# A mixture-of-experts layer: a gather issued in front of an add, a subtraction moved to VectorE, and a routing stage in another order

## The chip, the cores and the metric

The kernel runs on one core of a Trainium2 chip. The core has five engines that run at the same time, each through its own list of instructions: TensorE (PE, matrix products, with its weight loads shown apart as PEld), VectorE (DVE), ScalarE (ACT), GpSimd (POOL) and SyncE (SP, which here only issues transfers). They wait for each other on semaphores. Sixteen DMA engines move data between the large memory and the on-chip memory; SP and POOL put transfers on two different queues of theirs. The metric is the device time of one execution in microseconds (us).

## The reference, cut to what matters

One transformer layer on x of shape (2, 1024, 512), so T = 2048 tokens of 512 numbers:

```python
h = layernorm(x) * (1 + ca) + sa
x = x + ga * attention(h)               # causal, 16 heads of 32
h = layernorm(x) * (1 + cb) + sb
x = x + gb * ffn(h)

# ffn(h): 64 experts of 512 x 352, each token goes to 6 of them, at most 128 tokens each
scores = softmax(h @ gate_w.T)
topk_w, topk_idx = top_k(scores, 6)
...                                     # a token keeps its place among its expert's first 128, or is dropped
d = (silu(buf @ w_gate) * (buf @ w_up)) @ w_down          # for every expert
y = sum over a token's experts of topk_w * d
y = y + (silu(h @ sh_gate.T) * (h @ sh_up.T)) @ sh_down.T  # shared, hidden width 704
```

All inputs and the result are float32.

## The kernel before

It has four parts one after the other: modulation and first layer norm, attention, the **routing stage** (here from about 612 us of the trace), and the **expert stage** (from about 821 us to the end). The change touches the last two.

**Routing stage.** Four groups (`it` = 0 to 3) of 512 tokens, GT = 4 tiles of 128. For each group PE makes the attention's output projection (`output_projection`, L1115 in the trace), ACT reads it out with bias and gate into `yT` (`keep_y`, L1279), PE turns it token-wise (`turn_y`, L1128), DVE adds it to x, takes the layer norm's statistics and makes `h2` (`normalize`, L1359 to L1378), PE turns `h2` (`turn_h`, L1137), ACT copies it (L1294), PE makes the router's logits (`logits`, L1149), DVE picks six experts per token (`pick`, L1386 to L1411; one softmax step of it is on ACT, L1296), PE counts positions (`positions`, L1159 to L1164), and DVE works out each token's slot (`place`, L1420 to L1442). POOL then scatters the group's tokens into a table of slots (`scatter`, L1069: 24 indirect transfers). The projection uses four banks of PSUM in the order 2, 3, 1, 0; banks 1 and 0 are also those of logits and positions. Beside this the shared expert's weights, in two halves, are split into a rounded part (ACT, `round_shared`, L1269) and a rest (POOL, `split_shared`, L1061: three subtractions per half), written `sh_hi` and `sh_lo`.

In each engine's list the order is written out by hand. PE before: projection 0, `turn_y` 0, then per group projection it+1, `turn_h` it, `logits` it, `turn_y` it+1, `positions` it. DVE: `normalize` 0, then per group `pick` it, `normalize` it+1, `place` it. POOL: rest of half 0, scatter 0, rest of half 1, scatters 1 and 2, the gathers of the first four items, scatter 3.

**Expert stage.** A list of NI = 80 items: 64 routed ones (one expert, up to 128 tokens) and 16 shared ones (128 tokens each through the shared expert, in two halves). Four shared items come first, three last, the other nine stand between the routed ones, about one in seven. For item m POOL gathers its rows into one of XB = 4 buffers `xe` (`gather`, L943), PE turns them (`turn_rows`, L1187, which stands in the middle of the item before), then come gate and up products (`half`, L1198 routed, L1203 shared), the turn of the hidden rows (L1217) and the down product (`down`, L1238, done one item later). Two items later DVE weighs the result into one of AB = 4 buffers `dsc` (`weigh`, L1501 and L1506 routed, L1493 shared), and POOL adds it to the output in memory with an indirect transfer (L1092). SP loads the experts' weights into three buffers (`load_weights`, L931 to L934; 2112 KB each): expert e is loaded when PE and DVE have read expert e-3 for the last time.

POOL's list in the expert stage is, per item m: wait until `dsc` of m is written (`d_out`) and the add of m-1 has landed (`added`), add m, wait until `xe` of item m has been turned (`xt_mm`), gather m+4.

Of the kernel before, what the change touches and what calls it, by code (L numbers as in the profile page):

```python
# [22 lines left out]
P = 128  # L23
F32 = mybir.dt.float32
# [58 lines left out]
def build(nc, x, wqkv, bqkv, wo, bo, gatew, wgu, wd, shgu, shd, c, wmod, out):  # L83
# [9 lines left out]
    with ExitStack() as ctx:  # L93
# [792 lines left out]
        OUT_ORDER = (2, 3, 1, 0)  # L886
# [117 lines left out]
        with nc.Block() as block:  # L1004
# [52 lines left out]
            def _(pool):  # L1057
                def split_shared(q):
                    for n, (rows, cols) in enumerate(PIECES_OF_W):
                        pool.wait_ge(sh_hi, q * len(PIECES_OF_W) + n + 1)  # L1060
                        nc.gpsimd.tensor_tensor(sh_parts[q][1][0:rows, cols], wbuf[0][0:rows, cols],  # L1061
                                                sh_parts[q][0][0:rows, cols].bitcast(F32), ALU.subtract)\
                            .then_inc(sh_lo, 1)

# [9 lines left out]
                split_shared(0)  # L1074
                scatter(0)
                split_shared(1)
                for it in range(1, NGRP - 1):
                    scatter(it)
# [23 lines left out]
            def _(pe):  # L1102
                def output_projection(it):
                    if it >= NGRP:
                        return
                    pe.wait_ge(oT_in[it % 2], (it // 2 + 1) * 16)
                    for n, j in enumerate(OUT_ORDER):
                        if it:
                            pe.wait_ge(y_out, (it - 1) * KD + n + 1)
                        if j == 1:  # L1110
                            wait_for(pe, r_sub, it - 1)
                        elif j == 0:
                            wait_for(pe, pos_read, it - 1)
                        for k in range(KD):
                            last = nc.tensor.matmul(psum[:, j, :], woT[:, k, j * P:(j + 1) * P],  # L1115
                                                    oT[:, it % 2 * KD + k, :], start=(k == 0), stop=(k == KD - 1))
                        last.then_inc(y_mm, 1)

                def turn_y(it):
# [4 lines left out]
                    if it:  # L1124
                        pe.wait_ge(h2t_out, it * KD)
# [6 lines left out]
                def turn_h(it):  # L1132
                    pe.wait_ge(x1_done, it * GT + GT)
# [7 lines left out]
                def logits(it):  # L1141
# [3 lines left out]
                    if it + 1 < NGRP:  # L1145
                        pe.wait_ge(y_out, (it + 1) * KD + 3)
# [6 lines left out]
                def positions(it):  # L1153

                    pe.wait_ge(pick_ready, it + 1)
                    if it + 1 < NGRP:
                        pe.wait_ge(y_out, (it + 1) * KD + 4)
# [107 lines left out]
            def _(act):  # L1265
# [5 lines left out]
                def keep_y(it):  # L1271
# [5 lines left out]
                    for n, j in enumerate(OUT_ORDER):  # L1277
                        act.wait_ge(y_mm, it * KD + n + 1)
                        nc.scalar.activation(yT[:, j, :], psum[:, j, :], ACT.Identity, bias=boga[:, j, b:b + 1],  # L1279
                                             scale=modT[:, GA, j, b:b + 1]).then_inc(y_out, 1)  # L1280

                act.wait_ge(bg_ready, 1)
                keep_y(0)
                for it in range(NGRP):
                    if it < HALVES:
                        round_shared(it)
                    act.wait_ge(l2_var, it + 1)
                    nc.scalar.activation(std3, var3, ACT.Sqrt).then_inc(l2_std, 1)
                    keep_y(it + 1)
# [51 lines left out]
            def _(dve):  # L1341
# [9 lines left out]
                def normalize(it):  # L1351
                    if it >= NGRP:
                        return
                    b = it // HB
# [11 lines left out]
                    nc.vector.tensor_scalar(var3, mv3[:, :, 1], EPS, None, ALU.add).then_inc(l2_var, 1)  # L1366
                    dve.wait_ge(l2_std, it + 1)
# [221 lines left out]
```

## Time and profile before

| | |
|---|---|
| median of three executions | 1741.62 us (1738.82 to 1743.51) |
| the profiled execution's own time | 1742.04 us |
| its span in the trace | 1740.3 us |
| PE busy | 1428.6 us, 82% |
| DVE, ACT, POOL busy | 839.7, 602.1, 398.7 us |
| routing stage, 612 to 821 us | PE busy 113.5, DVE 117.8 of 209 us, granted PE clock 0.71 |
| expert stage, 870 to 1683 us | PE busy 656.4 of 813 us, granted PE clock 0.90, DMA engines busy 0.69 |

The profiled execution lies 0.4 us above the median of the three, so its rows may stand for them. Line numbers (L1187) are those of the kernel before. In a row of the trace a time in brackets is how long the engine stood idle before the instruction, with what ended that wait. The granted PE clock is a share of its full 2.4 GHz; 0.5 is its lower level, 1.2 GHz.

### The profile page before, as it was taken

Reading aid. Unit: us, or ns where it says so; the run is one execution under the profiler, and the core shown is the slowest. Engines: PE = TensorE matmul, PEld = TensorE weight load, DVE = VectorE, ACT = ScalarE, POOL = GpSimd, SP = SyncE. Lnnn points to the kernel's source line nnn. Section 1 sums busy time; section 2 is a strip of 40 time slices with the busy share of each in tenths; the row PEclk is TensorE's granted clock in tenths of the full one; section 3 lists DMA queues with packets and bytes.
Section 4 is the critical chain, followed back from the end, with each engine's and each line's share of the span. In section 5 each row is a group of like instructions: output and inputs, shape, how many; then the busy total and the mean of one; then the engine's idle time right before and its main releaser. Section 6 shows DMA issues by size and latency. Waiting matters only on the chain.

```text
span 1740.3 us, 25422 instructions
## 1 busy us (share of the span) xinstructions
PE 1428.6 (82%) x8884; PEld 998.0 (57%) x8884; DVE 839.7 (48%) x1663; ACT 602.1 (35%) x1315; POOL 398.7 (23%) x338
## 2 busy tenths in 40 slices
PE   6699989989999977552986878787797879787897
PEld 3256656656566634342964665566574647564666
DVE  5256646656656726763243343344443434343442
ACT  3155646646656722120122222121222222222221
POOL 0011010110110020757522222223222222122221
PEclk9899999999999987765998999899998989898999
DMA  7541332422422065043166676766766676667742
GB/s 266 134 98 56 74 86 57 98 64 80 98 62 62 2 234 193 10 140 124 27 186 213 197 234 207 223 197 206 245 198 208 190 242 203 222 189 219 242 105 37
DMA packets 83432, 257.88 MB, mean 148 GB/s; under 512 B 14176, under 2 KB 14560, under 8 KB 73952
## 3 DMA queue, kind: packets, MB, share of 16 engines
q1 hardware_dynamic: 61840, 212.77, 36.8%
q0 software_dynamic: 21456, 43.35, 12.8%
q8 instruction: 78, 1.28, 0.3%
q14 instruction: 58, 0.48, 0.1%
HBM read 186.99 MB, written 33.98 MB: 127 GB/s over the span
## 4 chain that ended last, share of the span: by engine, by line
PE 32%; DMA 14%; DVE 9%; issue 4%; POOL 4%; ACT 1%; POOLq 0%; DVEq 0%; ACTq 0%; SPq 0%
DMA xe<-h_dram,slot_tok 13%; PE psum L1198 13%; PE psum L1238 8%; PE psum L1203 6%; POOL out L1092 3%; PE psum L1187 2%; PE psum L1115 1%; DVE arena L1501 1%; POOL slot_dram L1069 1%; PE psum L1149 1%; ACT guT_hi L1319 1%; DVE x_mod L1374 1%; DVE arena L1506 1%; DVE arena L1378 1%; PE psum L1217 1%
## 5 line engine op out<-in xcount | busy, mean ns | idle before, releaser
L1198 PE MATMUL psum<-wbuf,arena 128*128 128x352 f32 x1024 | 362.6, 502 | 0.0
L1092 POOL DMA_INDIRECT out<-arena,slot_tok x80 | 134.6, 1683 | 635.7 <-DVE arena L1506 371.8
L1198 PEld LDWEIGHTS psum<-wbuf,arena 128*128 128x128 f32 x1024 | 211.3, 212 | 104.5 <-issue 30.0
L751 DVE TENSOR_REDUCE arena<-psum 128x1 f32<-128x128 f32 (+7 forms) x256 | 192.1, 753 | 151.4 <-PE psum L639 148.8
L712 ACT ACTIVATE arena<-psum,arena 128x128 f32<-128x128 f32 (+7 forms) x256 | 190.0, 743 | 113.7 <-DVE arena L751 110.1
L1327 ACT ACTIVATE arena<-psum 128x352 f32<-128x352 f32 x96 | 44.6, 465 | 500.1 <-PE psum L1198 347.6
L1187 PE MATMUL psum<-ident,xe 128*128 128x128 f32 x320 | 61.0, 323 | 177.9 <-DMA xe<-h_dram,slot_tok 177.9
L1479 DVE TENSOR_TENSOR guT_lo<-psum,guT_hi 128x256 fp32r<-128x256 f32 x192 | 59.3, 351 | 296.7 <-ACT guT_hi L1319 296.7
L622 PE MATMUL psum<-hT,wg 128*128 128x512 f32 x384 | 187.1, 616 | 9.6 <-PEq L181 7.7
L649 PE MATMUL psum<-ident,arena 128*128 128x128 f32 x1152 | 174.3, 277 | 2.5 <-ACT arena L529 1.9
L637 PE MATMUL psum<-ks,qs 128*128 128x512 f32 (+3 forms) x384 | 151.8, 454 | 16.1 <-issue 7.1
L1533 DVE TENSOR_TENSOR arena<-arena,psum 128x352 f32<-128x352 f32 x96 | 49.7, 518 | 211.2 <-PE psum L1198 178.6
L1187 PEld LDWEIGHTS psum<-ident,xe 128*128 128x128 f32 x320 | 43.2, 164 | 185.3 <-DMA xe<-h_dram,slot_tok 163.9
L529 ACT COPY arena<-psum 128x512 f32<-128x512 f32 (+2 forms) x192 | 101.9, 531 | 83.2 <-PE psum L649 81.7
L649 PEld LDWEIGHTS psum<-ident,arena 128*128 128x128 f32 x1152 | 124.0, 142 | 9.3 <-issue 3.1
L1069 POOL DMA_INDIRECT slot_dram<-entry,dest_u x96 | 95.5, 995 | 90.8 <-DVEq L103 62.4
L1537 DVE TENSOR_TENSOR wd_lo<-wbuf,wd_hi 128x1024 fp32r<-128x1024 f32 (+1 forms) x128 | 116.2, 949 | 0.0
L622 PEld LDWEIGHTS psum<-hT,wg 128*128 128x128 f32 x384 | 69.1, 198 | 66.5 <-issue 62.8
L537 POOL CAST arena<-arena 128x512 fp32r<-128x512 f32 x28 | 17.1, 610 | 391.0 <-ACT arena L503 322.8
L1336 ACT CAST wd_hi<-wbuf 128x1024 fp32r<-128x1024 f32 (+1 forms) x128 | 100.8, 843 | 0.0
L637 PEld LDWEIGHTS psum<-ks,qs 128*128 128x128 f32 x384 | 64.9, 192 | 61.9 <-issue 47.2
L529 DVE COPY arena<-psum 128x128 f32<-128x128 f32 (+3 forms) x192 | 92.4, 481 | 12.2 <-PE psum L649 12.2
(155 smaller groups left out, 2306.8 us busy)
## 6 DMA issues: line engine op xcount, KB each, us to landing
wbuf<-wgu SPq DMA_DIRECT2D x64, 1408.0 KB, 6.5
wbuf<-wd SPq DMA_DIRECT2D x64, 512.0 KB, 7.0
qs<-arena SPq DMA_DIRECT2D x124, 128.0 KB, 2.4
ks<-arena SPq DMA_DIRECT2D x124, 128.0 KB, 2.4
wbuf<-wd SPq DMA_DIRECT2D x64, 192.0 KB, 8.0
arena<-wmod SPq DMA_DIRECT2D x6, 1024.0 KB, 12.6
xs<-x SPq DMA_DIRECT2D x2, 2048.0 KB, 14.1
oT_dram<-arena SPq DMA_DIRECT2D x8, 512.0 KB, 2.9
```

Of the source, the lines that this page charges most:

```text
L529: ins = nc.scalar.copy(dst, src) if mine == 0 else nc.vector.tensor_copy(dst, src)
L622: last = nc.tensor.matmul(psum[:, p_bank(r, p), :], wg[:, k * 3 + part, :], hT[:, k, b * S + n * GN:b * S + (n + 1) * GN], start=(k == 0), ...
L637: nc.tensor.matmul(s[:, a:e], qs[b][:, h, i * P:(i + 1) * P], ks[b][:, h, a:e], start=True, stop=(e < w))
L649: last = nc.tensor.transpose(psum[:, BANKS[m % 2], (j - j0) * P:(j - j0 + 1) * P], prob[:, n % 4, j * P:(j + 1) * P], ident[:, :])
L712: nc.scalar.activation(prob[:, n % 4, 0:w], s_bank(n)[:, 0:w], ACT.Exp, bias=low[:, i % 2, h:h + 1], scale=-1.0, accum_out=den[:, i % 2, h ...
L751: nc.vector.tensor_reduce(low[:, i % 2, h:h + 1], s_bank(n)[:, 0:(i + 1) * P], AX_X, ALU.min)\
L1069: pool.indirect_dma_start(out=slot_dram, out_offset=bass.IndirectOffsetOnAxis(ap=dest_u[it % 2][:, t, k:k + 1], axis=0), in_=entry[it % 2] ...
L1092: pool.indirect_dma_start(out=out, out_offset=bass.IndirectOffsetOnAxis(ap=slot_tok[:, column(m):column(m) + 1], axis=0), in_=dsc[m % AB], ...
L1187: last = nc.tensor.transpose(psum[:, 0, k * P:(k + 1) * P], xe[m % XB][:, k * P:(k + 1) * P], ident[:, :])
L1198: last = nc.tensor.matmul(psum[:, 2 + up, 0:F], xeT[m % 2][:, k, :], gu_of(wbuf[e % WB])[:, k, cols], start=(k == 0), stop=(k == KD - 1))
L1238: last = nc.tensor.matmul(psum[:, d_bank(m), :], guT_parts[n % 2][x][0:w, k, :], parts[y][0:w, k, :], start=(q == 0 and k == 0 and (x, y) ...
L1537: i_ = nc.vector.tensor_tensor(wd_parts[e % 2][1][0:rows, ks, :], wd_of(wbuf[e % WB])[0:rows, ks, :], wd_parts[e % 2][0][0:rows, ks, :].bi ...
```

## The change

1. In the expert stage the gather of item m+4 stands in front of the waits for add m, for all items from m = 4 on; before it stood behind add m. The gather's own waits go with it.
2. The rest of the shared weights is made on DVE (`rest_of_shared`), at the end of the first two groups' work, and no longer on POOL.
3. The routing stage: `normalize` is cut in two, `add_and_measure` and `normalize`, and the first of group it+1 stands in front of `pick` it. PE's list per group is now `turn_h` it, `turn_y` it+1, `logits` it, projection it+2, `positions` it. The projection uses two banks of PSUM, 2 and 3, in turns, and waits for the read-out of the one before the last. ACT's list follows.

```diff
-                split_shared(0)
-                scatter(0)
-                split_shared(1)
-                for it in range(1, NGRP - 1):
+                for it in range(NGRP - 1):
                     scatter(it)
...
                 for m in range(NI):
+                    if m >= FIRST:
+                        gather(pool, m + XB)
                     wait_alone(pool, d_out, m + 1)
                     if m:
                         wait_alone(pool, added, m * 16)
...
-                    if m + XB == FIRST:
-                        pool.wait_ge(tok_ready, 2)
-                    gather(pool, m + XB)
+                    if m < FIRST:
+                        if m == 0:
+                            pool.wait_ge(tok_ready, 2)
+                        gather(pool, m + XB)
...
-                    for n, j in enumerate(OUT_ORDER):
-                        if it:
-                            pe.wait_ge(y_out, (it - 1) * KD + n + 1)
...
+                    for j in range(KD):
+                        wait_for(pe, y_out, it * KD + j - 1)
                         for k in range(KD):
-                            last = nc.tensor.matmul(psum[:, j, :], woT[:, k, j * P:(j + 1) * P],
+                            last = nc.tensor.matmul(psum[:, 2 + j % 2, :], woT[:, k, j * P:(j + 1) * P],
...
+                output_projection(1)
                 for it in range(NGRP):
-                    output_projection(it + 1)
                     turn_h(it)
+                    turn_y(it + 1)
                     logits(it)
-                    turn_y(it + 1)
+                    output_projection(it + 2)
                     positions(it)
...
                 keep_y(0)
+                deviation(0)
+                keep_y(1)
+                round_shared(0)
                 for it in range(NGRP):
...
+                    deviation(it + 1)
                     act.wait_ge(r_sub, it + 1)
                     nc.scalar.activation(lexp[:, :, :], lsub, ACT.Exp).then_inc(r_exp, 1)
+                    keep_y(it + 2)
+                    if it + 1 < HALVES:
+                        round_shared(it + 1)
...
+                add_and_measure(0)
                 normalize(0)
+                rest_of_shared(0)
                 for it in range(NGRP):
+                    add_and_measure(it + 1)
                     pick(it)
                     normalize(it + 1)
                     place(it)
+                    if it + 1 < HALVES:
+                        rest_of_shared(it + 1)
```

`rest_of_shared(q)` does on DVE what `split_shared(q)` did on POOL: three subtractions, of 128x2816, 128x1024 and 96x512 numbers, each after its piece of `sh_hi`.

POOL in the expert stage, from the add of item 2 on (`L1092` is the add, `L943` the gather into buffer `xe` 0 to 3; in brackets the semaphores that it waits for). Before:

```order
L1092 DMA out<-arena,slot_tok 2048x512 [waits d_out,added]
L943 DMA xe<-h_dram,slot_tok 128x512 [waits xe_in2,xt_mm]
L1092 DMA out<-arena,slot_tok 2048x512 [waits d_out,added]
L943 DMA xe<-h_dram,slot_tok 128x512 [waits xe_in3,xt_mm]
L1092 DMA out<-arena,slot_tok 2048x512 [waits d_out,added]
L943 DMA xe<-h_dram,slot_tok 128x512 [waits xe_in0,xt_mm]
L1092 DMA out<-arena,slot_tok 2048x512 [waits d_out,added]
```

And now (`L1083` the add, `L942` the gather):

```order
L1083 DMA out<-arena,slot_tok 2048x512 [waits d_out,added]
L942 DMA xe<-h_dram,slot_tok 128x512 [waits xe_in2,xt_mm]
L1083 DMA out<-arena,slot_tok 2048x512 [waits d_out,added]
L942 DMA xe<-h_dram,slot_tok 128x512 [waits xe_in3,xt_mm]
L942 DMA xe<-h_dram,slot_tok 128x512 [waits xe_in0,xt_mm]
L1083 DMA out<-arena,slot_tok 2048x512 [waits d_out,added]
L942 DMA xe<-h_dram,slot_tok 128x512 [waits xe_in1,xt_mm]
```

After the add of item 3 two gathers stand in a row; from there on the gather right behind add m is that of item m+5, where it was that of item m+4.

PE at the start of the routing stage, before (projection, `turn_y`, projection, `turn_h`, logits, `turn_y`, first of positions):

```order
L1115 MATMUL psum<-arena 128x512 x16
L1128 MATMUL psum<-ident,arena 128x128 x16
L1115 MATMUL psum<-arena 128x512 x16
L1137 MATMUL psum<-ident,arena 128x128 x16
L1149 MATMUL psum<-arena 128x64 x16
L1128 MATMUL psum<-ident,arena 128x128 x16
L1159 MATMUL psum<-picked,before_bf 128x64
```

And now (`L1102` is the projection, `L1114` `turn_y`, `L1122` `turn_h`, `L1133` the logits, `L1142` positions):

```order
L1102 MATMUL psum<-arena 128x512 x16
L1114 MATMUL psum<-ident,arena 128x128 x16
L1102 MATMUL psum<-arena 128x512 x16
L1122 MATMUL psum<-ident,arena 128x128 x16
L1114 MATMUL psum<-ident,arena 128x128 x16
L1133 MATMUL psum<-arena 128x64 x16
L1102 MATMUL psum<-arena 128x512 x16
L1142 MATMUL psum<-picked,before_bf 128x64
```

`turn_y` of the next group moved in front of the logits, and a projection, now one group further ahead, moved between logits and positions.

## Rows read from the trace of the kernel before

**Rows 1.** Busy us by stretch: PE, PEld, DVE, ACT, POOL; then PEclk, DMA share, GB/s

```profile
612.00:821.00 209.00, 113.54 (x442) 73.28 (x443) 117.76 (x266) 40.93 (x54) 94.78 (x81) 0.71 0.41 143
870.00:1683.00 813.00, 656.36 (x2740) 487.52 (x2739) 334.49 (x575) 202.96 (x445) 203.19 (x144) 0.90 0.69 209
```

**Rows 2.** Waits, 870 to 1683 us: engine, line, waited for; total, times, longest

```profile
POOL out L1092 <- DVE arena L1506: 361.9, 43, 13.2
...
PEld psum L1187 <- DMA xe<-h_dram,slot_tok: 163.9, 29, 7.7
...
POOL out L1092 <- DMA out<-arena,slot_tok: 106.4, 17, 6.9
```

**Rows 3.** Order of time, PE, line L1187: start, length, engine, line

```profile
870.45 0.60 PE L1187 MATMUL psum<-ident,xe 128*128 128x128 f32 x4
...
1047.39 0.60 PE L1187 MATMUL psum<-ident,xe 128*128 128x128 f32 x4
...
1054.98 0.60 PE L1187 MATMUL psum<-ident,xe 128*128 128x128 f32 x4
...
1683.19 0.60 PE L1187 MATMUL psum<-ident,xe 128*128 128x128 f32 x4
...
1696.58 0.60 PE L1187 MATMUL psum<-ident,xe 128*128 128x128 f32 x4
...
1709.60 0.60 PE L1187 MATMUL psum<-ident,xe 128*128 128x128 f32 x4
```

**Rows 4.** Order of time, all engines, one routed item's weighing and its add

```profile
1078.32 0.60 PE L1187 MATMUL psum<-ident,xe 128*128 128x128 f32 x4
...
1081.08 0.69 DVE L1506 TENSOR_TENSOR arena<-arena 128x512 f32<-128x512 f32 x1
...
1082.68 2.13 POOL L1092 DMA_INDIRECT out<-arena,slot_tok  x1 [12.79 <-DVE arena L1506]
```

**Rows 5.** Order of time, POOL, two adds and the gather between them

```profile
1004.26 2.13 POOL L1092 DMA_INDIRECT out<-arena,slot_tok  x1 [12.43 <-DVE arena L1506]
1006.69 1.07 POOL L943 DMA_INDIRECT xe<-h_dram,slot_tok  x1 [0.30 <-issue]
1014.66 1.59 POOL L1092 DMA_INDIRECT out<-arena,slot_tok  x1 [6.89 <-DMA out<-arena,slot_tok]
```

**Rows 6.** The gather's line L943: its transfers from issue to landing

```profile
DMA to landing us min/median/max: 3.4/4.5/9.4
```

**Rows 7.** The add's line L1092: its transfers from issue to landing

```profile
DMA to landing us min/median/max: 4.5/4.9/9.6
```

**Rows 8.** Tile wbuf: count, ns min/median/max, first and last start; landing of loads

```profile
L1198 PE MATMUL psum<-wbuf,arena x1024: 457/459/795, 874.9 to 1685.7; 128*128 128x352 f32 x171
...
L1537 DVE TENSOR_TENSOR wd_lo<-wbuf,wd_hi x128: 678/950/1220, 881.1 to 1688.7; 128x1024 fp32r<-128x1024 f32 x64, 96x512 fp32r<-96x512 f32 x64
...
DMA to landing us min/median/max: 5.7/7.0/12.6
```

**Rows 9.** The page's DMA queues: the queue of POOL's transfers

```profile
q0 software_dynamic: 21456, 43.35, 12.8%
```

**Rows 10.** Waits in the routing stage, 615 to 821 us

```profile
DVE arena L1386 <- PE psum L1149: 34.8, 4, 12.1
```

**Rows 11.** Order of time, POOL: first transfers of scatters 0, 1, 2; first gather

```profile
696.79 1.08 POOL L1069 DMA_INDIRECT slot_dram<-entry,dest_u  x1 [44.87 <-DVEq L103]
...
744.63 0.99 POOL L1069 DMA_INDIRECT slot_dram<-entry,dest_u  x1 [7.01 <-DVEq L103]
...
785.86 0.98 POOL L1069 DMA_INDIRECT slot_dram<-entry,dest_u  x1 [10.56 <-DVEq L103]
...
817.22 1.09 POOL L943 DMA_INDIRECT xe<-h_dram,slot_tok  x1 [0.30 <-issue]
```

**Rows 12.** Order of time, DVE beside POOL's subtractions, 727 to 738 us

```profile
728.53 9.18 DVE L1422 TENSOR_TENSOR carry<-carry,gsum 128x64 f32<-128x64 f32 x1
```

**Rows 13.** Order of time, PE: a quarter of a projection

```profile
740.21 6.39 PE L1115 MATMUL psum<-arena 128*128 128x512 f32 x8 [12.43 <-DVE arena L1426]
```

More of the change, by code:

```diff
@@ L884, in build @@
         dest = sb("dest", [P, GT, TOPK], scope=scope)
-        OUT_ORDER = (2, 3, 1, 0)
         T_BANKS = 4
@@ L1057, in _ @@
             def _(pool):
[L1058 to L1063, printed above, removed]
                 def scatter(it):
@@ L1106, in output_projection @@
                     pe.wait_ge(oT_in[it % 2], (it // 2 + 1) * 16)
-                    for n, j in enumerate(OUT_ORDER):
-                        if it:
-                            pe.wait_ge(y_out, (it - 1) * KD + n + 1)
[L1110 to L1113, printed above, removed]
+                    for j in range(KD):
+                        wait_for(pe, y_out, it * KD + j - 1)
                         for k in range(KD):
-                            last = nc.tensor.matmul(psum[:, j, :], woT[:, k, j * P:(j + 1) * P],
+                            last = nc.tensor.matmul(psum[:, 2 + j % 2, :], woT[:, k, j * P:(j + 1) * P],
                                                     oT[:, it % 2 * KD + k, :], start=(k == 0), stop=(k == KD - 1))
@@ L1123, in turn_y @@
                     pe.wait_ge(y_out, it * KD + KD)
-                    if it:
-                        pe.wait_ge(h2t_out, it * KD)
+                    wait_for(pe, h2t_out, it * KD)
                     for t in range(GT):
@@ L1132, in turn_h @@
                 def turn_h(it):
-                    pe.wait_ge(x1_done, it * GT + GT)
                     for t in range(GT):
@@ L1144, in logits @@
                         pe.wait_ge(w3_in, 16)
-                    if it + 1 < NGRP:
-                        pe.wait_ge(y_out, (it + 1) * KD + 3)
+                    wait_for(pe, r_sub, it)
                     for t in range(GT):
@@ L1155, in positions @@
                     pe.wait_ge(pick_ready, it + 1)
-                    if it + 1 < NGRP:
-                        pe.wait_ge(y_out, (it + 1) * KD + 4)
+                    wait_for(pe, pos_read, it)
                     for t in range(GT):
@@ L1276, in keep_y, with deviation @@
                         act.wait_ge(yt_mm, it * GT)
-                    for n, j in enumerate(OUT_ORDER):
-                        act.wait_ge(y_mm, it * KD + n + 1)
-                        nc.scalar.activation(yT[:, j, :], psum[:, j, :], ACT.Identity, bias=boga[:, j, b:b + 1],
+                    for j in range(KD):
+                        act.wait_ge(y_mm, it * KD + j + 1)
+                        nc.scalar.activation(yT[:, j, :], psum[:, 2 + j % 2, :], ACT.Identity, bias=boga[:, j, b:b + 1],
                                              scale=modT[:, GA, j, b:b + 1]).then_inc(y_out, 1)
+                def deviation(it):
+                    if it >= NGRP:
+                        return
+                    act.wait_ge(l2_var, it + 1)
+                    nc.scalar.activation(std3, var3, ACT.Sqrt).then_inc(l2_std, 1)
                 act.wait_ge(bg_ready, 1)
                 keep_y(0)
+                deviation(0)
+                keep_y(1)
+                round_shared(0)
                 for it in range(NGRP):
[L1285 to L1289, printed above, removed]
                     act.wait_ge(h2t_mm, it + 1)
@@ L1349, in then, with rest_of_shared, add_and_measure @@
                     wait_alone(dve, r_v, done[0])
-                def normalize(it):
+                def rest_of_shared(q):
+                    for n, (rows, cols) in enumerate(PIECES_OF_W):
+                        dve.wait_ge(sh_hi, q * len(PIECES_OF_W) + n + 1)
+                        nc.vector.tensor_tensor(sh_parts[q][1][0:rows, cols], wbuf[0][0:rows, cols],
+                                                sh_parts[q][0][0:rows, cols].bitcast(F32), ALU.subtract)\
+                            .then_inc(sh_lo, 1)
+                def add_and_measure(it):
                     if it >= NGRP:
                         return
-                    b = it // HB
                     x_of = [xs[:, it % 2 * GT + t, :] for t in range(GT)]
@@ L1366, in normalize @@
                     nc.vector.tensor_scalar(var3, mv3[:, :, 1], EPS, None, ALU.add).then_inc(l2_var, 1)
+                def normalize(it):
+                    if it >= NGRP:
+                        return
+                    b = it // HB
+                    x_of = [xs[:, it % 2 * GT + t, :] for t in range(GT)]
                     dve.wait_ge(l2_std, it + 1)
```

## The prediction

> **What bounds the kernel now.** I read the stages first. In the expert stage PE is busy 656 of 813 us at a granted clock of 0.90 [rows 1]; the waits there show why it isn't more: 29 times PE stands still, 163.9 us in all and at most 7.7, until the rows of the next item have been gathered [rows 2]. No other wait ahead of PE's work there is of that size. In the routing stage no engine is busy for 60% of the time [rows 1], so it is a chain through all of them that sets the end, and its last link is POOL: the first gather (817.22) follows scatter 2 at once [rows 11].
>
> What PE would need without waits comes from its spacing. Two turns of rows in a row with no wait between them, in a routed stretch, lie 1054.98 - 1047.39 = 7.59 us apart, two shared ones 1709.60 - 1696.58 = 13.02 [rows 3]. From the first routed item's turn (870.45) to that of the first shared item of the tail (1683.19) there are 64 routed and 9 shared items: 64 x 7.59 + 9 x 13.02 = 603 us, where 812.7 were taken. So **209.7 us are lost**: 163.9 in the waits, the other 45.8 in what follows them, since routed products take up to 795 ns where the median is 459 [rows 8]; the clock stands below full after a wait.
>
> Why the wait is there: the weighed result of an item is written 3.45 us after the turn of the rows three items on (1081.08 + 0.69 against 1078.32), the add is issued 0.9 later [rows 4], the gather 2.4 after the add's start (1004.26 to 1006.69) [rows 5], and it lands 4.5 us (median) to 9.4 later [rows 6]. Sum: 11.3 to 16.2 us after that turn of rows; the next turn would want it after 7.59. Missing: 3.7 to 8.6 us, and the 29 waits are 5.65 long on average.
>
> **The change part by part.**
>
> *The gather in front.* Behind add m now comes the gather of item m+5, not m+4. Nothing between add and gather is new, but the rows are wanted one item later, after 2 x 7.59 = 15.2 us. The same 11.3 to 16.2 then leave 3.9 us spare, or 1.0 missing. The gather brings its own waits in front of the add: item m must have been turned. Queued behind them on POOL are add m, through it DVE's weighing four items on, and the next gathers. The gather follows add m-1, which comes after the turn of the rows of m+2 [rows 4], so the wait costs nothing; that cover is gone only if PE falls three items behind. One wait stays: the gather of item 7 still follows add 3, which I price like the others, 5.65 + 45.8 / 29 = 7 us.
>
> What is late next is the DMA engines or the add. The engines are busy for 0.69 x 813 = 561 us of this stretch [rows 1]; a pair of gather and add costs 0.128 x 1740.3 / 80 = 2.8 us of them (all of that queue's time on the 80 pairs, an upper bound) [rows 9], so a routed item needs (561 - 9 x 2.8) / 64 = 8.4 us, 0.8 more than PE. A shared item takes PE 13.0 us and the DMA engines 2.8, and the three weight buffers let loads run ahead there; in all 561 is less than 603. So the pace of routed items lies between 7.59 and 8.4, and I take the middle, **8.0**: 64 x 0.41 = 26 us given back. Gain of this part: 209.7 - 7 - 26 = **177 us**; with PE's own pace 203, with 8.4 throughout 151.
>
> One rule of the Trainium skill bears on the pace. The rows show gathers that take 4.5 us at the median and 9.4 at worst [rows 6]. "DMA: Bandwidth & Descriptors", section "Queues, rings and completion order", says that each DMA engine goes round the queues that have work, packet by packet; by it a gather would slip between the packets of a weight load and always be near its 4.5, PE would never wait, and the sum would be the one with 203. The spread of the rows speaks for less than that.
>
> *The rest of the shared weights.* Three subtractions per half of 2816 + 1024 + 512 columns. DVE has a subtraction of the same kind on 1024 columns, 1220 ns [rows 8], so a half costs 4352 x 1.19 ns = 5.2 us, twice on DVE. What goes away on POOL stood beside a row of DVE that took 9.18 us for an addition of 64 columns [rows 12]; nearly all of it was a stall, about 9 us. On this account the move is even to within 2 us; its point is that it frees both lists.
>
> *The routing stage's order.* What counts is when scatter 2 starts (785.86); then come 24 transfers and the first gather, 31.4 us [rows 11], as before. Scatters start 47.8 and 41.2 us apart. DVE waits four times for logits, 34.8 us in all, 12.1 at most [rows 10]; 41.2 less that 12.1 leaves 29.1 us of DVE's own work per group. Now 6 us of adding and measuring stand where it waited, and PE has the logits ready by then. I put scatter 0 where it was, 696.8: DVE no longer waits there for logits (a quarter of 34.8, some 9 us), but ACT's read-out of projection 1 and its rounding stand in front of the copies, and DVE has 5.2 us more. Scatter 1 follows after 29.1 + 5.2 = 34.3, scatter 2 after 29.1 + 1: 696.8 + 34.3 + 30.1 = 761.2, 24.7 us earlier. POOL itself would allow 696.8 + 2 x 31 = 759, 27 us. On the other side stands PE: a quarter of a projection took 6.39 us at the low clock [rows 13], a projection 25.6; with turns, logits and positions on top I put such a group at the 41 us of now, and half the gain is gone: 12 us. The two banks cost PE nothing as long as ACT reads a bank in less than a quarter takes. I take **22 us**, ends 10 and 27.
>
> **Sum**, against the profiled execution's own 1742.0 us (0.4 above the median of the three): 1742.0 - 22 - 177 = **1543 us**.
>
> **The rivals.**
>
> *PE's own pace throughout.* Loads run far enough ahead, gathers land within their 15.2 us: 1742 - 22 - 203 = 1517. For it: 561 us of DMA work fit into 603. Against: they would have to be spread evenly, at 93%.
>
> *The add becomes the bound.* Add m waits until add m-1 has landed. At the pace of 7.59 a weight load is always under way, and the slow adds are the ones beside a load: the add at 1004.26 let the next go only at 1014.66, 10.4 us later [rows 5], and 17 such waits stand there already [rows 2]. It decides from the point where a landing takes longer than the pace less 0.9, so about 7; the median is 4.9, the longest 9.6 [rows 7]. If every add were slow, 64 x 10.4 + 117 + 7 = 790 and the time 1742 - 22 - 23 = 1697; if half are, about 1620. Against: an add held back starts later in the load and so waits less for its end.
>
> *The DMA queues fill up: slower.* Every load, with a gather and an add inside it, takes the longest landing seen, 12.6 us [rows 8], and loads no longer overlap: 64 x 12.6 + 117 + 7 = 930, 118 more than now, so 1742 - 22 + 118 = 1838. It decides from (812.7 + 22 - 124) / 64 = 11.1 us per routed item. Against: the median landing is 7.0.
>
> *The change doesn't do what it says.* The gather isn't earlier where it counts, because add m is itself held by the add before it from the first items on; then the routing stage alone gains: 1720, or with nothing there either 1742.
>
> **How the numbers follow.** Forecast with pace 7.8 to 8.9 (1525 to 1600): 0.45. PE's pace (1500 to 1525): 0.22. Adds bound, in part or all (1600 to 1700): 0.25. No earlier gather: 0.05, of which 0.02 without any gain. Slower: 0.03. The range 1505 to 1640 leaves out about half of the adds' case, the last two, and the lowest bit of the second: 0.2. Faster by over 0.3% (about what a measurement of this kernel can tell from no change): 0.95; within: 0.02; slower: 0.03.
>
> **What the profile after would show.** If right: PE's wait for gathers in the expert stage falls from 164 us to under 40, turns of rows in routed stretches lie 7.6 to 8.5 us apart, the granted clock there rises to 0.97 or more, the DMA engines' share to 0.85 or more; the first gather stands near 795 us, scatter 2 near 763; no DVE row like that of 9.18 us is left. If the add's case holds, POOL's waits for its own adds grow past 200 us and turns of rows lie over 9 us apart. If the low clock holds in the routing stage, scatters 1 and 2 stay about 41 us apart. Wrong would be the whole argument if PE's waits went to the weights instead of the gathers.

## The result, and the profile after

The changed kernel takes **1538.8 us** (median of four executions, 1534.2 to 1539.4); the kernel before took 1742.6 on the same chip (median of four). The ratio is 0.8825 (95% interval 0.8799 to 0.8851). Predicted were 1543, between 1505 and 1640. The profiled execution took 1538.26 us, so its rows may stand for the median. One execution each of the kernel before and of the run with early gathers below had a lower mean granted clock (0.795 and 0.908), took 92 and 23 us longer than its like, and is left out of the figures.

Busy time by stretch of the changed kernel (PE, PEld, DVE, ACT, POOL; then granted clock, DMA share, GB/s), routing stage and expert stage, to be held against [rows 1]:

```profile
612.00:796.00 184.00, 105.71 (x443) 68.66 (x444) 113.99 (x271) 38.05 (x52) 78.54 (x76) 0.75 0.46 161
845.00:1480.00 635.00, 610.33 (x2741) 460.09 (x2740) 333.30 (x575) 202.35 (x447) 207.87 (x145) 0.99 0.86 268
```

In the expert stage PE is now busy 610 of 635 us at a clock of 0.99, where it was 656 of 813 at 0.90. The same work takes less busy time, too: the routed products last 463 ns on average instead of 502, since the granted clock falls after waits and there are few of them left. The rows of items 6 and 7 below show it: eight products take 2.53 us where no wait stands before them (granted clock 1.00 from 860 to 868 us) and 4.89 after a wait of 4.15 (0.51, the lower level, from 871.6 to 877.4).

The waits of that stretch (engine, line, waited for; total, times, longest), to be held against [rows 2]. L1171 turns the rows, L1083 is the add, L1502 and L1515 weigh:

```profile
PEld psum L1171 <- DMA xe<-h_dram,slot_tok: 29.4, 19, 4.4
...
POOL out L1083 <- DMA out<-arena,slot_tok: 246.1, 45, 9.3
POOL out L1083 <- DVE arena L1502: 59.8, 10, 11.7
POOL out L1083 <- DVE arena L1515: 55.9, 9, 10.8
```

PE's wait for gathers fell from 163.9 to 29.4 us. POOL, which used to wait 361.9 us for routed results to add, waits 55.9 for them (L1515); it now mostly waits until its last add has landed: 246.1 us instead of 106.4.

The turns of rows (start, length) of the first routed item, of items 6, 7 and 8 (those of 6 and 7 with the eight routed products behind them), of the last routed item and of the first two shared ones of the tail, to be held against [rows 3]:

```profile
845.00 0.60 PE L1171 MATMUL psum<-ident,xe 128*128 128x128 f32 x4
...
859.71 0.60 PE L1171 MATMUL psum<-ident,xe 128*128 128x128 f32 x4
860.15 2.53 PE L1182 MATMUL psum<-wbuf,arena 128*128 128x352 f32 x8
...
871.61 1.12 PE L1171 MATMUL psum<-ident,xe 128*128 128x128 f32 x4 [4.15 <-DMA xe<-h_dram,slot_tok]
872.52 4.89 PE L1182 MATMUL psum<-wbuf,arena 128*128 128x352 f32 x8
...
882.02 0.60 PE L1171 MATMUL psum<-ident,xe 128*128 128x128 f32 x4
...
1472.09 0.60 PE L1171 MATMUL psum<-ident,xe 128*128 128x128 f32 x4
1479.68 0.60 PE L1171 MATMUL psum<-ident,xe 128*128 128x128 f32 x4
1493.06 0.60 PE L1171 MATMUL psum<-ident,xe 128*128 128x128 f32 x4
```

1479.68 - 845.00 = 634.7 us, where 812.7 were taken: **178.0 us** less. How long transfers take from issue to landing, first the gather's line, then the add's (both POOL's), then the weight loads (SP's), to be held against [rows 6 to 8]:

```profile
DMA to landing us min/median/max: 3.4/7.0/10.4
```

```profile
DMA to landing us min/median/max: 4.4/7.1/11.7
```

```profile
DMA to landing us min/median/max: 5.9/8.4/12.9
```

All three became slower at the median, the gather from 4.5 to 7.0, the add from 4.9 to 7.1, the loads from 7.0 to 8.4.

In the routing stage, POOL's first transfers of scatters 0, 1 and 2 and the first gather, to be held against [rows 11]:

```profile
694.42 3.20 POOL L1061 DMA_INDIRECT slot_dram<-entry,dest_u  x1 [171.90 <-DVEq L103]
...
728.78 0.98 POOL L1061 DMA_INDIRECT slot_dram<-entry,dest_u  x1 [0.49 <-issue]
...
760.87 0.98 POOL L1061 DMA_INDIRECT slot_dram<-entry,dest_u  x1 [0.30 <-issue]
...
791.78 1.09 POOL L942 DMA_INDIRECT xe<-h_dram,slot_tok  x1 [0.30 <-issue]
```

Scatter 1 and scatter 2 no longer wait for DVE: POOL issues 72 transfers in a row, 1.35 us each. The first gather stands 25.4 us earlier. PE's first turn of rows, before and now:

```profile
820.72 1.09 PE L1187 MATMUL psum<-ident,xe 128*128 128x128 f32 x4 [21.27 <-DMA xe<-h_dram,slot_tok]
```

```profile
795.45 1.09 PE L1171 MATMUL psum<-ident,xe 128*128 128x128 f32 x4 [23.45 <-DMA xe<-h_dram,slot_tok]
```

The account closes: 25.3 us to the first turn of rows (820.72 to 795.45), 178.0 in the expert stage, half a microsecond at the seams, together 203.8 = 1742.04 - 1538.26.

### The profile page after: what moved, and what is told of

Read it like the earlier page. It is cut to its first block, busy times and chain, and to the rows that moved or that the text cites. A ratio compares the mean times of both kernels' runs of the same rounds, so it can differ in the third digit from the quotient of the medians.

```text
span 1536.5 us, 25413 instructions
## 1 busy us (share of the span) xinstructions
PE 1370.8 (89%) x8884; PEld 963.5 (63%) x8884; DVE 834.5 (54%) x1669; ACT 598.1 (39%) x1313; POOL 386.4 (25%) x332
## 4 chain that ended last, share of the span: by engine, by line
PE 33%; DMA 13%; DVE 6%; issue 4%; POOL 2%; ACT 1%; POOLq 0%; DVEq 0%; SPq 0%; ACTq 0%
PE psum L1182 10%; PE psum L1222 9%; PE psum L1187 8%; DMA out<-arena,slot_tok 8%; DMA xe<-h_dram,slot_tok 5%; PE psum L1102 2%; PE psum L1171 2%; POOL slot_dram L1061 1%; PE psum L1201 1%; POOL out L1083 1%; DVE arena L1510 1%; DVE x_mod L1378 1%; DVE arena L1382 1%; DVE picked L1415 0%; DMA arena<-wo 0%
## 5 line engine op out<-in xcount | busy, mean ns | idle before, releaser
L1182 PE MATMUL psum<-wbuf,arena 128*128 128x352 f32 x1024 | 328.0, 463 | 0.0
L1083 POOL DMA_INDIRECT out<-arena,slot_tok x80 | 132.9, 1662 | 453.7 <-DMA out<-arena,slot_tok 250.4
L1182 PEld LDWEIGHTS psum<-wbuf,arena 128*128 128x128 f32 x1024 | 191.1, 192 | 88.9 <-issue 2.9
L1061 POOL DMA_INDIRECT slot_dram<-entry,dest_u x96 | 98.8, 1029 | 201.0 <-DVEq L103 172.2
L942 POOL DMA_INDIRECT xe<-h_dram,slot_tok x80 | 95.5, 1193 | 26.3 <-issue 22.6
L662 PE MATMUL psum<-arena 128*32 128x128 f32 x2304 | 94.4, 279 | 3.7 <-DVE arena L761 3.0
L1171 PE MATMUL psum<-ident,xe 128*128 128x128 f32 x320 | 50.1, 280 | 48.1 <-DMA xe<-h_dram,slot_tok 48.0
## 6 DMA issues: line engine op xcount, KB each, us to landing
wbuf<-wd SPq DMA_DIRECT2D x64, 192.0 KB, 10.1
```

The source lines that it names most:

```text
L1061: pool.indirect_dma_start(out=slot_dram, out_offset=bass.IndirectOffsetOnAxis(ap=dest_u[it % 2][:, t, k:k + 1], axis=0), in_=entry[it % 2] ...
L1083: pool.indirect_dma_start(out=out, out_offset=bass.IndirectOffsetOnAxis(ap=slot_tok[:, column(m):column(m) + 1], axis=0), in_=dsc[m % AB], ...
L1182: last = nc.tensor.matmul(psum[:, 2 + up, 0:F], xeT[m % 2][:, k, :], gu_of(wbuf[e % WB])[:, k, cols], start=(k == 0), stop=(k == KD - 1))
```

## The experiments

**The parts alone.** First the kernel before with the gather in front and nothing else:

```diff
                 for m in range(NI):
+                    if m >= FIRST:
+                        gather(pool, m + XB)
                     wait_alone(pool, d_out, m + 1)
...
```

> The kernel before with the first part of the change alone: from item 4 on the gather stands in front of the waits of the add. Theory: the parts add up, and the gather alone gives what the expert stage lost between the two traces (870.45 to 1683.19 us before, 845.00 to 1479.67 after, 812.7 to 634.7): 178 us, so about 1565 us. Rival: the gain in the expert stage needs the lists freed in the routing stage too; then the turns of rows keep a part of their waits and the time is over 1580 us.

Measured: 1566.1 us (1565.0 to 1567.2; before 1738.3), ratio 0.9028 (0.9006 to 0.9049). The gather alone is worth 172 us; its expert stage, from the first routed turn to the shared tail, takes 638.4 us.

Then the changed kernel with the gather behind the add again:

```diff
                 for m in range(NI):
-                    if m >= FIRST:
-                        gather(pool, m + XB)
                     wait_alone(pool, d_out, m + 1)
...
+                    gather(pool, m + XB)
...
```

> The changed kernel with the gather put back behind the add: the routing stage's order and the rest of the shared weights on VectorE alone. Theory: it gives what the first gather moved between the traces, 817.22 to 791.78 us, 25 us, so about 1717 us. Rival (TensorE at its lower clock takes part of it): 12 us, 1730.

Measured: 1716.8 us (1710.4 to 1717.2), ratio 0.9882 (0.9852 to 0.9913): 21.5 us for routing and the rest of the shared weights together. The two add up to 194, some 10 less than the whole's 204. Of this 4 us are the expert stage (638.4 in the first run instead of 634.7), and 4 us lie in the kernel before, which took 1742.6 on the one chip and 1738.3 on the other; so the parts add up as far as these runs can tell.

Third, the kernel before with only the rest of the shared weights on DVE:

```diff
-                split_shared(0)
-                scatter(0)
-                split_shared(1)
...
                 normalize(0)
+                rest_of_shared(0)
                 for it in range(NGRP):
...
                     place(it)
+                    if it + 1 < HALVES:
+                        rest_of_shared(it + 1)
```

> The kernel before with the rest of the shared weights on VectorE alone, order and banks as before. Theory A, the sum of the prediction: two halves of 5 us on VectorE against a stall of 9 us, even to within 2 us: 1740 to 1745. Theory B: VectorE waited 9.4 and 9.8 us for logits at the two places where the rest now stands, so the added work hides in these waits, while the stall of 9 us and some 4 us of slowed instructions go: scatter 2 starts 9 to 13 us earlier and the time is 1730 to 1734.

Measured: 1729.6 us (1724.9 to 1735.2), ratio 0.9956 (0.9936 to 0.9977): some 8 us faster (4 to 11 by the interval), not even. DVE's second rest of this run and the wait for logits behind it (L1383) show why, in order of time:

```profile
692.93 4.83 DVE L1344 TENSOR_TENSOR sh_lo<-wbuf,sh_hi 128x2816 fp32r<-128x2816 f32 x3 [0.16 <-DVE entry L1439]
700.62 0.42 DVE L1383 TENSOR_REDUCE arena<-psum 128x4 f32<-128x256 f32 x1 [2.87 <-PE psum L1139]
```

In the kernel before, DVE waited there for logits without the rest:

```profile
705.59 0.42 DVE L1386 TENSOR_REDUCE arena<-psum 128x4 f32<-128x256 f32 x1 [9.81 <-PE psum L1149]
```

The 4.83 us were taken out of a wait (9.81 to 2.87), while the stall of [rows 12], which lay on the path, is gone: the same addition takes 0.23 us. From scatter 0 to scatter 1, where the stall had stood, this run takes 37.0 us (693.78 to 730.82) instead of 47.8.

Fourth, the reverse: the changed kernel with the rest on POOL.

```diff
-                for it in range(NGRP - 1):
+                split_shared(0)
+                scatter(0)
+                split_shared(1)
+                for it in range(1, NGRP - 1):
                     scatter(it)
...
-                rest_of_shared(0)
...
```

> The changed kernel with the rest of the shared weights back on GpSimd, in front of scatter 0 and scatter 1 as before; order, banks and gathers as changed. Theory A (the move is even): 1537 to 1541. Theory B: GpSimd is now the bound of the routing stage, its scatters stand back to back, so the 9.7 us of subtractions between scatter 0 and scatter 1 lie on the path: first gather 8 to 12 us later, 1547 to 1551 us.

Measured: 1543.3 us (1542.4 to 1547.1), ratio 0.8892 (0.8871 to 0.8914): 4.5 us slower than the changed kernel by absolute times, which lies between the two forecasts. But the two were measured on different chips, and by the ratios (0.8892 and 0.8825) the difference is 12 us; that it is slower is clear, by how much is not. POOL and DVE in that run, in order of time, the second half of the rest and what DVE did beside it, and the first gather:

```profile
721.90 9.67 POOL L1060 TENSOR_TENSOR sh_lo<-wbuf,sh_hi 128x2816 fp32r<-128x2816 f32 x3
```

```profile
726.36 5.25 DVE L1367 TENSOR_SCALAR arena<-arena 128x4 f32<-128x4 f32 x1
```

```profile
794.33 1.09 POOL L942 DMA_INDIRECT xe<-h_dram,slot_tok  x1 [0.30 <-issue]
```

POOL, now the last engine of the stage, pays 9.67 us for the subtractions and saves 2.1 on its first transfer (1.08 instead of 3.20): from scatter 0 to the first gather it takes 103.4 us (690.89 to 794.33), 6 more than the 97.4 of the changed kernel. The place of scatter 0 itself says nothing, since it varies from 690.2 to 697.4 between the runs that have this routing order. DVE was stopped again, for 5.25 us on an instruction of four columns, until POOL was done (726.36 + 5.25 = 731.61, 721.90 + 9.67 = 731.57). This stall no longer counts, since POOL is behind DVE. The expert stage of this execution took 641.2 us, where the changed kernel's own two traces have 634.7 and 637.8; that part was not followed.

**Distance or place?** The kernel before with a fifth row buffer, so that the gather still stands behind the add, but of the item five ahead:

```diff
-        XB = 4
+        XB = 5
...
-                    if m + XB == FIRST:
+                    if m == 0:
                         pool.wait_ge(tok_ready, 2)
+                        gather(pool, FIRST)
                     gather(pool, m + XB)
```

> The kernel before with a fifth buffer for gathered rows and the gather left behind the add: behind add m comes the gather of item m+5. Theory: what counts is the distance of one item, not the place in front of the add's waits; it gives what the first part of the change gives, about 1565 us. Rival: the gather must not stand behind the add's waits at all; then the waits of TensorE stay and the time is 1700 us or more.

Measured: 1558.5 us (1553.4 to 1566.4; before 1737.8), ratio 0.8961 (0.8931 to 0.8991). In the median this is 8 us better than the gather in front, in the profiled executions 1 us worse (1566.4 and 1565.0), and these were taken on two chips, so no more than "as much" can be said. The waits for gathers are 25.7 us in all, against 32.4 with the gather in front, the expert stage 636.5 us against 638.4, and item 7 no longer waits. Not the place in the list counts but how many items ahead the gather behind an add is.

If one item of distance is good, are three better? The changed kernel with six buffers and the gather of item m+6 in front of add m:

```diff
-        XB = 4
+        XB = 6
...
                 for m in range(NI):
-                    if m >= FIRST:
-                        gather(pool, m + XB)
+                    if m == 1:
+                        for i in range(FIRST, XB + 1):
+                            gather(pool, i)
+                    if m:
+                        gather(pool, m + XB)
...
```

> The changed kernel with six buffers for gathered rows, the gather of item m+6 in front of add m, from item 1 on. 29.4 us of waits for gathers are left in the changed kernel's expert stage. Theory: they are gathers that land late by up to 10.4 us; with two items more of distance nearly all of them go, item 7's wait of 4.4 us too: 1510 to 1518 us. Rival: the DMA engines are the bound in the last items of a run of routed ones; then the waits move to the weights or to the adds, and less than 10 us are gained: over 1529.

Measured: **1504.7 us** (1503.4 to 1507.1), ratio 0.8666 (0.8640 to 0.8692), 34 us below the changed kernel and better than expected. Busy time from its first routed turn of rows to the shared tail, then POOL's waits there:

```profile
842.60:1445.60 603.00, 603.00 (x2747) 459.09 (x2746) 332.76 (x578) 201.70 (x450) 200.90 (x140) 1.00 0.88 281
```

```profile
POOL out L1086 <- DMA out<-arena,slot_tok: 303.3, 58, 8.3
POOL out L1086 <- PE psum L1172: 30.6, 5, 8.6
```

PE never waits for rows and has the full clock (1.00); from the first routed turn (842.58) to that of the shared tail (1443.95) it is 601.4 us, PE's own pace of 603. The DMA engines are busy for 0.88 of it and keep up. And POOL waits for the landing of its adds more than ever, 303 us: the adds are late here too, but nothing that PE wants soon stands behind them.

**What is left in the changed kernel.** 634.7 - 601.4 = 33 us (36 by a second trace of the changed kernel, 637.8 us, from another chip). Of these 33, 7 are item 7's wait for the gather that still follows add 3: its turn and the next came (11.90 - 7.59) + (10.41 - 7.59) = 7.1 us late. For the other 26 there are two candidates: the weight loads that make gathers land late, and the adds that hold the gathers up. For the first, the changed kernel with the down weights of experts 3 to 63 not loaded (those of the first three are used again):

```diff
             sp.dma_start(gu_of(buf), gu_rows.rearrange("p (k f) -> p k f", k=KD)).then_inc(done, 16)
+            if gu_alone:
+                return
...
```

> The changed kernel, but from expert 3 on only the gate and up weights are loaded (1408 of 2112 KB); the down weights are those of the expert three before, so this part of the computation is left out. Theory (the late gathers and slow adds come from the weight loads on the same DMA engines): gathers and adds land earlier, the 29 us of waits for gathers shrink to some 5, those of GpSimd for its adds from 246 us to below 150; 1510 to 1520 us. Rival (the chain of adds by itself, 1.6 us of issue and a landing each): waits of the adds stay over 200 us and the time within 8 us of 1539.

Measured: 1514.5 us (two executions, 1514.1 and 1514.9), ratio 0.8718 (0.8686 to 0.8750). For the second, adds of odd items go to a second array, so that add m waits for add m-2 (the two arrays are not added up):

```diff
-                    if m:
-                        wait_alone(pool, added, m * 16)
+                    if m > 1:
+                        wait_alone(pool, added[m % 2], m // 2 * 16)
...
-                        out=out, out_offset=...
+                        out=(out, out2)[m % 2], out_offset=...
...
```

> The changed kernel, but adds of odd items go to a second array that starts as a copy of the same rows, each chain with its own semaphore, so an add waits only for the add of the item two before; the second array is not added into the result, so half of the adds are left out of it. The routing stage has 4 MB more to store. Theory (late gathers come from the DMA engines, not from adds waiting for adds): the waits of GpSimd for adds fall below 60 us, but those of TensorE for gathers stay within 20 to 40 us and the time within 8 us of 1539. Rival (the chain of adds holds the gathers up): waits for gathers fall below 12 us and the time to 1520 or less.

Measured: 1527.2 us (1525.9 and 1528.5), ratio 0.8791 (0.8757 to 0.8825). The waits of the expert stage, first with less weights (PE's for gathers, POOL's for adds), then with two chains of adds (PE's, and POOL's, now for DVE's weighing alone):

```profile
PEld psum L1173 <- DMA xe<-h_dram,slot_tok: 8.0, 5, 5.3
...
POOL out L1085 <- DMA out<-arena,slot_tok: 180.5, 40, 8.2
```

```profile
PEld psum L1179 <- DMA xe<-h_dram,slot_tok: 21.4, 15, 5.6
...
POOL out L1090 <- DVE arena L1523: 238.6, 52, 11.0
```

And their gathers, from issue to landing, in the same order:

```profile
DMA to landing us min/median/max: 3.4/5.4/9.0
```

```profile
DMA to landing us min/median/max: 3.3/8.1/10.7
```

The stretch from the first routed turn to the shared tail takes 612.2 us with less weights, 624.3 with two chains. Item 7 comes 8.1 and 7.3 us late in these two runs as well; nearly all of what is left with less weights is this (612.2 - 601.4 = 10.8). So neither account is right alone, and neither theory came true in all its signs: the adds' waits fell to 180.5 us, not below 150, and two chains gave a time between its two forecasts. Without the adds' chain 10 of the 33 us go, although gathers then land later still, at 8.1; with lighter loads 22 go, and both gathers and adds land at 5.4. The run with less weights thus does not part loads from chain, since lighter loads shorten the chain, too.

How the two meet is seen in the changed kernel at the end of a run of routed items, in order of time (all engines: a weighing, the turns of rows, adds, gathers):

```profile
1007.56 2.10 POOL L1083 DMA_INDIRECT out<-arena,slot_tok  x1 [5.72 <-DVE arena L1515]
...
1013.52 0.69 DVE L1515 TENSOR_TENSOR arena<-arena 128x512 f32<-128x512 f32 x1
...
1018.63 1.60 POOL L1083 DMA_INDIRECT out<-arena,slot_tok  x1 [7.59 <-DMA out<-arena,slot_tok]
...
1020.53 1.06 POOL L942 DMA_INDIRECT xe<-h_dram,slot_tok  x1 [0.30 <-issue]
...
1028.18 0.66 PE L1171 MATMUL psum<-ident,xe 128*128 128x128 f32 x4 [0.86 <-DMA xe<-h_dram,slot_tok]
```

The result is weighed at 1014.21, but the add before it, issued at 1007.56, lands only at 1018.6. The add goes out 4.4 us after its result, where the prediction had 0.9, so the gather behind it is 3.5 us late; and it takes 7.6 to land, 3.1 more than the median of before: the turn of rows that wants it waits.

**The routing stage's new end.** If POOL's scatters are the end of it now, PE stands idle for 23.45 us, from 772 to 795, only because the first gathers are behind 72 of them. The changed kernel with these four gathers (they need no slots) in front of scatter 2:

```diff
-                for it in range(NGRP - 1):
+                for it in range(NGRP - 2):
                     scatter(it)
...
-                scatter(NGRP - 1)
+                for it in range(NGRP - 2, NGRP):
+                    scatter(it)
...
-                    if n == 2 * FIRST - 3:
+                    if n == 2 * FIRST - 1:
                         take_slots()
```

> The changed kernel, with the gathers of the first four items in front of scatter 2 instead of behind it, and the reading of the slots two units later on VectorE. In the changed kernel PE stands idle from 771.8 to 795.45 us, until the first gather, which POOL could issue only behind 72 scatters at 1.35 us each. Theory (POOL's list of scatters is now the end of the routing stage): the first turn of rows falls from 795.5 to about 772, but the slots of the routed items are there only after scatter 3, which ends at 829 as before; the first routed gather stays near 832 and the first routed turn moves from 845.0 to about 837. Gain 8 us: about 1531. Rival (something else sets the start of the routed items, for instance VectorE, which stands still until the slots have arrived): first routed turn at 843 or later, time within 3 us of 1539.

Measured: 1531.5 us (1530.6 to 1537.7), ratio 0.8813 (0.8792 to 0.8834); the unaltered changed kernel on the same chip:

> The changed kernel once more, unaltered, on the same chip as the two others, so that small differences can be told: 1537 to 1541.

1538.7 us (1537.1 to 1540.3), ratio 0.8846 (0.8828 to 0.8864). PE in the run with early gathers, the first turn of rows and the first routed one:

```profile
771.92 1.11 PE L1172 MATMUL psum<-ident,xe 128*128 128x128 f32 x4 [2.38 <-DVE arena L1431]
...
832.89 1.12 PE L1172 MATMUL psum<-ident,xe 128*128 128x128 f32 x4 [9.05 <-DMA xe<-h_dram,slot_tok]
```

Against the trace of the changed kernel on this chip the shared items start 19.2 us earlier (771.92, there 791.14), the routed ones 8.7 (832.89, there 841.55), since they wait for the slots; the expert stage takes 639.4 us, there 637.8, and 6 to 7 us remain: a little under the forecast, and clear of the rival's nothing. (The trace shown at the top was taken on another chip; its first routed turn is at 845.00 and its expert stage 634.7, so places and stages of one kernel differ by some 3 us.)

Both together, six buffers and early gathers:

> Six row buffers with the gather of item m+6 in front of add m (as in the run with six buffers), and the first four gathers in front of scatter 2. Theory: the two gains lie in different stages and add up: the expert stage without any wait for gathers (1504.7) and 8 us from the start: about 1497. Rival: the earlier start is eaten by waits for gathers or for the adds in the expert stage: 1502 or more.

Measured: **1498.5 us** (1496.1 to 1501.6), ratio 0.8609 (0.8591 to 0.8626). This is the fastest version, 40 us below the changed kernel on the same chip (1538.7). Against six buffers alone it is 6 us less, but that run was on another chip, where the kernel before was 3 us faster, so this difference is not firm.

## Why the prediction was right, and where its steps were not

**The bound and the gather's 177 us: right.** Of 209.7 us lost, 7 were to stay and 26 to be given back, which leaves 177; the stage became 178.0 us shorter, and the gather alone moved the time by 172. Item 7 behaved as priced: 7.1 us late.

**The pace of 8.0: the number right by luck, its reason wrong.** (634.7 - 117 - 7) / 64 = 7.98 us per routed item. But the step took it as the middle between PE's 7.59 and a need of the DMA engines of 8.4. That need does not exist: with six buffers the stage runs at 7.57 without a wait for rows, at a DMA share of 0.88, or 531 us of 603, not the 561 that were counted. The same bytes were moved (813 us at 209 GB/s and 603 us at 281 are both 170 MB), so the busy time of [rows 1] is no fixed price of these bytes; why they kept the engines busy for longer at the slower pace was not looked into. What slows the changed kernel instead are the two lengths of the place shown at the end of a run of routed items. Its add waits 4.4 us for the landing of the one before, where the prediction's spare of 3.9 us was worked out with 0.9; this wait is the term that the sum did not have. And the gather lands after 7.6 us, where the spare was worked out with 4.5; this lay inside the range of [rows 6], up to 9.4, but was taken at the old median. At this place either alone, 3.5 or 3.1 us more, would have fitted into the spare; the two together, 6.6, do not. The last rival of the prediction named the first of them, an add held by the add before it, but had it cost the whole gain.

**The add as a bound: half right.** Its sign was POOL waiting over 200 us for its adds, and that came true (246.1); its other sign, turns of rows over 9 us apart, did not, but for single ones: a run of routed items starts at 7.59 and ends at 8 to 10. The rival had the right place and the wrong form. The chain of adds is no limit of rate (with six buffers it runs at 7.57, with 303 us of waits); it is a delay of the gather behind it, and distance takes it away. Whether an add held back waits less for the end of a load, as the prediction argued, no run tested.

**PE's own pace (1517): not reached by the changed kernel, reached with six buffers.** The 601.4 us of that run are the 603 of the sum. On this the prediction weighed a rule of the Trainium skill, "DMA: Bandwidth & Descriptors", section "Queues, rings and completion order", that each DMA engine goes round its queues packet by packet, and read from it that a gather would stay near 4.5 us beside a load. No run here shows the order of packets; what the prediction read from the rule did not come true, since gathers took 7.0 us at the median and up to 10.4, and with six buffers, where PE has its own pace, 7.7.

**The rest on DVE, "even to within 2 us": wrong.** Alone it gains some 8 us. The 2 x 5.2 us were sized well (4.83 each) but set against the 9 us of stall as if both lay on the path; the second one lay in DVE's wait for logits. The step forgot its own row: 34.8 us of such waits [rows 10].

**The routing stage, 22 us between 10 and 27: right in sum.** 25.4 us in the trace, 21.5 in time for the run of it alone. Scatter 2 was put at 761.2 and came at 760.87, scatter 1 34.3 us after scatter 0 and came after 34.4. That these agree is luck: the forecast derived them from DVE's work, while the rows show POOL as the end, which the prediction had only as a bound (759); and scatter 0 came 2.4 us earlier than put, the step from scatter 1 to 2 took 2.0 longer. The low clock of the projection did not return: a whole one took 13.9 to 15.0 us, not 25.6. The two banks cost 1.1 us in one place (707.32, PE waited so long for ACT before the second half of projection 3).

**The signs.** PE's wait under 40 (29.4), clock at least 0.97 (0.99), DMA share at least 0.85 (0.86), first gather near 795 (791.8), no row of 9.18 (the same instruction takes 0.23): these came true. Turns of rows 7.6 to 8.5 us apart came true only in the mean: most are at 7.59, the late ones at 8.6 to 10.1.

## What to carry to other kernels

When a request stands behind a slow acknowledged step in one engine's list, count the distance between request and use in items, and give the chain of acknowledgements its own wait in the sum; one more buffer may do what a reordering does, and here two buffers and an earlier start gave another 40 us. A busy share of the DMA engines, multiplied by the time, is no demand: the same 170 MB took 561 us of it here and 531 there. And work moved to another engine costs nothing where it falls into a wait that is already there (DVE's 4.83 us in a wait of 9.81), so look up that wait before adding its duration to the path.

## What the runs showed of the hardware that was not expected

- A subtraction of POOL on on-chip memory stops certain DVE instructions until it ends, to the last tenth of a microsecond: an addition of 64 columns for 9.18 us [rows 12], and, where the order was another, a one-operand instruction on four columns for 5.25. "SBUF — State Buffer" of the Trainium skill, section "SBUF: two separate sides", tells of a port pair that the two engines hold exclusively for a whole instruction; the rows agree with that. DVE's additions out of PSUM beside the same subtraction kept their 0.67 us.
- The first indirect transfer of POOL after 172 us without work took 3.20 us instead of 1.08, and so it did in every run without subtractions on POOL (3.19 to 3.20 after 170 to 175 us); with the subtractions, 26 to 45 us before it, it took 1.08. Why was not tried.
- PE at a DMA share of 0.88 ran 603 us without a wait for rows, while the same engines with a lower share (0.69) in the kernel before kept it waiting for 164: between these two order and distance decided, not the load. (In the changed kernel itself lighter loads did help, by 22 us of its stage.)
